# The prologue, solve and router steps of one software-pipelined loop put in another order, three of them in another turn

## The diff under test

ORDER is written anew for all engines. Of the larger moves: P.norm (the squared norm of the keys by TensorE, then on ScalarE Relu, Ln and Exp) went from the middle of the turn before to the start of the turn that uses it, between O.sq and O.red; R.xT went from the second half of the turn to a place between Q.T2 and P.cum; P.tokk and P.tokb went behind P.cum and Q.X3; P.lg went behind Q.W0, and Q.X3 ahead of O.yn; Q.X0 went ahead of Q.S0. R.put, R.cnt and R.xn are taken one turn earlier, F.load one turn earlier as well. The waits follow the order: P.tokk waits for R.xT's copy, P.lg for P.tokk's copy, and Q.W0 for O.yn. Every operation keeps its operands and shapes.

```diff
--- before.py
+++ after.py
...
-ORDER = """Q.S1:-1 O.sq:-1 P.lg:1 O.red:-1 Q.T2:0 P.tokb:0 O.yn:-1 P.tokk:0 R.xn:-2 Q.X3:0 P.cum:1 P.key:1 P.decay:1 P.ar:1
-P.bP:1 P.kP:1 Q.T3:0 P.g:1 F.stats:3 Q.W0:0 P.k:2 P.M:1 O.zT:-1 P.masks:1 P.rt:1 P.q:1 F.rstd:3 Q.A0:0 R.put:-3
-R.cnt:-3 P.r:2 Q.S0:0 Q.X0:1 P.vc:1 R.xT:-2 F.xn:3 P.norm:2 Q.T0:1 O.out:-1 F.load:4 O.add:-1 R.stats:-1 Q.W1:0
-R.lg:-2 R.rstd:-1 R.top:-2 P.v:2 P.lv:2 Q.X1:1 P.lwa:2 F.xT:3 Q.T1:1 F.xx:3 P.wup:2 Q.A1:0 P.vga:2 Q.X2:1""".split()
+ORDER = """Q.S1:-1 O.sq:-1 P.norm:1 O.red:-1 Q.T2:0 R.xT:-2 P.cum:1 Q.X3:0 O.yn:-1 P.key:1 P.ar:1 P.decay:1 P.tokk:0 P.kP:1
+P.tokb:0 P.bP:1 Q.W0:0 P.lg:1 Q.T3:0 P.g:1 P.k:2 P.M:1 O.zT:-1 P.rt:1 Q.A0:0 P.vc:1 P.masks:1 P.r:2 Q.X0:1 Q.S0:0
+R.lg:-2 R.top:-2 F.stats:3 F.load:5 Q.T0:1 O.out:-1 Q.W1:0 O.add:-1 F.rstd:3 R.stats:-1 P.q:1 R.rstd:-1 R.put:-2 P.v:2
+F.xn:3 Q.X1:1 R.cnt:-2 P.lv:2 P.lwa:2 Q.T1:1 F.xT:3 Q.A1:0 R.xn:-1 F.xx:3 P.vga:2 P.wup:2 Q.X2:1""".split()
...
         wgsq_ok wg_ps wgmax_ok wgln_ok wginv_ok wgn_ok wr_ps wr_ok up_in down_in stored ids_put issued biased res_ok
-        stats1_ok mom1_ok sd1_ok rstd1_ok lessm_ok xn_ok xT_ps xT_carry xT_ok xx_ok mix_ok k_ps kk_ok sq_ok r_ps v_ps
-        v_ok lv_ps lv_ok vd_ok lwa_ps lw_ok la_ok vga_ps a_ok t1_ok vg_ok vs_ok v2_ok wup_ps lg_ps lg_ok g_ps g_ok
-        cum_ps prod_ok invp_ok nrm_ps nmax_ok lnk_ok key_ok rt_ps rt_ok kP_ok tokk_ps tokk_ok tokb_ps tokb_ok vsum_ok
+        stats1_ok mom1_ok sd1_ok rstd1_ok lessm_ok xn_ok xT_ps xT_carry xT_ok xx_ok mix_ok k_ps kk_ok r_ps v_ps v_ok
+        lv_ps lv_ok vd_ok lwa_ps la_ok vga_ps a_ok vg_ok vs_ok v2_ok wup_ps sig_ok lg_ps lg_ok g_ps g_ok cum_ps prod_ok
+        invp_ok nrm_ps nmax_ok lnk_ok nrm_ok key_ok rt_ps rt_ok kP_ok bP_ok tokk_ps tokk_ok tokb_ps tokb_ok vsum_ok
...
                     pool.wait_ge(s["v_ok"], n)
-                    after(pool, "vc_ok", i)
...
                 elif step == "P.q":
-                    pool.wait_ge(s["v2_ok"], n)
...
                     act.wait_ge(s["kk_ok"], n)
-                    A.activation(ksq, kk, ACT.Square).then_inc(s["sq_ok"], 1)
+                    A.activation(ksq, kk, ACT.Square)
...
                     act.wait_ge(s["lwa_ps"], n)
-                    A.activation(low_w[0:64, :], ps[0:64, 1, 0:NT], ACT.Tanh).then_inc(s["lw_ok"], 1)
+                    A.activation(low_w[0:64, :], ps[0:64, 1, 0:NT], ACT.Tanh)
...
                         last = A.activation(pair(t1, h2), pair(iclr, h2), ACT.Identity, scale=head_of["k_a"][:, h2:h2 + 1], bias=less_k_a[:, h2:h2 + 1])
-                    last.then_inc(s["t1_ok"], 1)
+                    last
...
                     act.wait_ge(s["wup_ps"], n)
-                    A.activation(flat(sig_w), ps[:, 3, :], ACT.Sigmoid)
+                    A.activation(flat(sig_w), ps[:, 3, :], ACT.Sigmoid).then_inc(s["sig_ok"], 1)
...
                     act.wait_ge(s["lnk_ok"], n)
-                    A.activation(inv, inv, ACT.Exp, scale=-0.5, bias=lift)
+                    A.activation(inv, inv, ACT.Exp, scale=-0.5, bias=lift).then_inc(s["nrm_ok"], 1)
...
                     dve.wait_ge(s[f"rows_in{par}"], 32 * (i // 2 + 1))
+                    after(dve, "res_ok", i)
...
                 elif step == "P.k":
+                    after(dve, "lg_ps", i)
...
                 elif step == "P.key":
+                    dve.wait_ge(s["nrm_ok"], n)
                     V.tensor_tensor(kk, kk, inv, ALU.mult).then_inc(s["key_ok"], 1)
-                    dve.wait_ge(s["t1_ok"], n)
...
                 elif step == "P.kP":
+                    dve.wait_ge(s["invp_ok"], n)
+                    after(dve, "tokk_ps", i)
...
                     dve.wait_ge(s["key_ok"], 3 * i + 3)
-                    dve.wait_ge(s["invp_ok"], n)
-                    V.tensor_tensor(bP, bn, invp, ALU.mult)
+                    after(dve, "tokb_ps", i)
+                    V.tensor_tensor(bP, bn, invp, ALU.mult).then_inc(s["bP_ok"], 1)
                 elif step == "P.vc":
+                    dve.wait_ge(s["v2_ok"], n)
...
                     pe.wait_ge(s["mix_ok"], 6 * i + 5)
-                    pe.wait_ge(s["nmax_ok"], n)
+                    pe.wait_ge(s["kk_ok"], n)
+                    after(pe, "rt_ok", i)
+                    after(pe, "run_ok", i - 3)
...
                 elif step == "P.wup":
-                    pe.wait_ge(s["lw_ok"], n)
...
                         pe.wait_ge(s["weights_in"], 16 * 10)
-                    after(pe, "xT_ok", i + 2, 1 * SLABS)
+                    after(pe, "tokk_ok", i)
...
                     pe.wait_ge(s["lg_ok"], n)
-                    after(pe, "tokk_ok", i)
...
                 elif step == "P.cum":
-                    pe.wait_ge(s["vg_ok"], n)
+                    pe.wait_ge(s["sig_ok"], n)
...
                 elif step == "P.norm":
-                    pe.wait_ge(s["sq_ok"], n)
-                    after(pe, "rt_ok", i)
-                    after(pe, "run_ok", i - 4)
+                    pe.wait_ge(s["a_ok"], n)
...
                 elif step == "P.tokk":
-                    after(pe, "lg_ok", i + 2, 1 * SLABS)
+                    after(pe, "xT2_ok", i - 1)
...
                 elif step == "P.tokb":
-                    after(pe, "a_ok", i + 2, 1 * SLABS)
+                    after(pe, "nmax_ok", i + 2, 1 * SLABS)
...
                 elif step == "P.M":
-                    pe.wait_ge(s["kP_ok"], n)
+                    pe.wait_ge(s["bP_ok"], n)
...
                     pe.wait_ge(s["u_ok"], 4 * i + 1)
+                    after(pe, "sa_ok", 2 * i - 1)
...
                     pe.wait_ge(s["x_ok"], 4 * i + 1)
+                    after(pe, "s_ok0", i)
...
                 elif step == "Q.T3":
-                    pe.wait_ge(s["x_ok"], 4 * i + 4)
...
                 elif step == "Q.W0":
-                    pe.wait_ge(s["vc_ok"], n)
+                    pe.wait_ge(s["x_ok"], 4 * i + 4)
+                    after(pe, "yn_ok", i)
...
                 elif step == "R.lg":
-                    after(pe, "nmax_ok", i + 5, 1 * SLABS)
                     pe.wait_ge(s["xT2_ok"], n)
-                    after(pe, "run_ok", i)
...
                 elif step == "R.cnt":
-                    after(pe, "rt_ok", i + 5, 1 * SLABS)
...
                     mul(ps[:, 1, 0:CH * E], cst["before"], flat(onehot[:, 0:CH, :]), start=True, stop=False)
```

## The computation

```python
h = take(table, x) + bias
# attention: r, k, v, w, a, g are projections of token-shifted mixes of layernorm(h)
kk = k * k_k / max(norm(k * k_k over a head), 1e-12);  k = k * (1 + (a - 1) * k_a)
for each token:                                       # state S is 64 x 64 for a head
    sa = S @ (-kk)
    S  = S * w + outer(sa, kk * a) + outer(v, k)
    y  = S @ r
h = h + ((groupnorm(y) + (r . k . r_k) * v) * g) @ Wo
# experts
xn = layernorm(h); e = argmax(softmax(xn @ w_red @ wg_n.T)); score = max of it
h = h + score * (gelu(xn @ W1[e] + b1[e]) @ W2[e] + b2[e])
```

## Where the time went without the edit

| what | before |
|---|---|
| median of 3 | 596.59 us (586.34 to 600.31) |
| profiled execution | 586.34 us, span 584.5 us |
| granted TensorE clock, mean | 0.873 |
| TensorE matmul busy | 473.9 us, 81% of the span |
| VectorE / ScalarE / GpSimd busy | 310.7 / 295.0 / 206.6 us |
| stretch 110 to 410 us, TensorE | six starts of P.M (line 926), a turn each |
| ScalarE copy of 128x512 from PSUM (line 490) | mean 587 ns |

### Profiler output for the unedited kernel

The page is one execution under the profiler, slowest core; times in us unless marked ns, Lnnn a source line. Parts: engine busy times, 40 slices in busy tenths (PEclk is TensorE's granted clock), DMA queues, the critical chain, the costliest instruction groups (busy, mean ns, idle before and its releaser), DMA issues. The chain is left out here.

```text
span 584.5 us, 19330 instructions
## 1 busy us (share of the span) xinstructions
PE 473.9 (81%) x8501; PEld 367.1 (63%) x8501; DVE 310.7 (53%) x722; ACT 295.0 (50%) x516; POOL 206.6 (35%) x180
## 2 busy tenths in 40 slices
PE   0668999989999988698898997989553059999991
PEld 0437687877777776377687786878442026666670
DVE  4438585596695695379569656441124203333331
ACT  3585856757856855385783681241242024333330
POOL 3207354253353245035235234211031134545431
PEclk9967998999989999699999997655755569999997
DMA  6350000000000004000100100101980132332310
GB/s 213 116 207 3 19 3 21 3 3 21 3 3 21 2 4 53 5 3 12 31 2 3 39 2 3 38 4 43 185 351 36 41 90 74 99 101 90 101 55 19
DMA packets 11221, 31.05 MB, mean 53 GB/s; under 512 B 2361, under 2 KB 3387, under 8 KB 10882
## 3 DMA queue, kind: packets, MB, share of 16 engines
q1 hardware_dynamic: 6850, 18.57, 9.6%
q0 software_dynamic: 4288, 11.24, 7.4%
HBM read 22.47 MB, written 7.34 MB: 51 GB/s over the span
## 5 line engine op out<-in xcount | busy, mean ns | idle before, releaser
L542 DVE SCALAR_TENSOR_TENSOR arena<-arena 128x256 f32<-128x256 f32 x96 | 50.6, 576 | 11.0 <-PE ps L860 10.4
L1180 PE MATMUL ps<-arena 128*128 x92 | 45.2, 614 | 0.3 <-issue 0.3
L1197 PE MATMUL ps<-arena 128*128 x184 | 43.8, 379 | 0.8 <-ACT arena L490 0.8
L331 POOL DMA_INDIRECT out<-arena x23 | 22.9, 995 | 55.6 <-DVE arena L779 55.6
L817 PE MATMUL ps<-arena 128*128 128x256 f32 x128 | 36.2, 431 | 5.6 <-issue 5.6
L810 PE MATMUL ps<-arena 128*128 128x256 f32 x128 | 37.5, 445 | 3.0 <-DVE arena L542 2.5
L769 DVE TENSOR_TENSOR arena<-ps,arena 128x512 f32<-128x512 f32 x23 | 15.9, 692 | 39.4 <-PE ps L1180 39.4
L1197 PEld LDWEIGHTS ps<-arena 128*128 128x128 f32 x184 | 33.1, 190 | 5.3 <-issue 1.5
L478 ACT COPY arena<-ps 128x256 f32<-128x256 f32 x23 | 8.6, 373 | 51.0 <-PE ps L1172 51.0
L817 PEld LDWEIGHTS ps<-arena 128*128 128x128 f32 x128 | 26.3, 216 | 10.8 <-issue 6.6
L810 PEld LDWEIGHTS ps<-arena 128*128 128x128 f32 x128 | 27.0, 220 | 8.5 <-issue 3.4
(11 more groups left out here) (273 smaller groups left out, 1282.8 us busy)
## 6 DMA issues: line engine op xcount, KB each, us to landing
arena<-W SPq DMA_DIRECT2D x16, 512.0 KB, 11.8
rows_of<-arena SPq DMA_DIRECT2D x8, 513.0 KB
arena<-b SPq DMA_DIRECT2D x1, 2048.0 KB, 20.5
arena<-W SPq DMA_DIRECT2D x4, 256.0 KB, 4.2
arena<-b SPq DMA_DIRECT2D x1, 1024.0 KB, 22.3
arena<-consts SPq DMA_DIRECT2D x1, 847.0 KB, 4.4
arena<-rows_of,arena POOLq DMA_INDIRECT x23, 3.5
out<-arena POOLq DMA_INDIRECT x23, 2.5
```

The lines of the kernel that those rows point to most:

```text
L331: pool.indirect_dma_start(out=out[:, :], out_offset=bass.IndirectOffsetOnAxis(ap=mine[:, q:q + 1], axis=0), in_=o_s[q % OB], in_offset=Non ...
L542: last = V.scalar_tensor_tensor(out=mix[j % 3][:, p, :], in0=xx[:, p].rearrange("p b t -> p (b t)"), scalar=mixed_by[MIXES[j]][:, p:p + 1] ...
L1180: last = mul(ps[:, 2 + q % 2, :], x_sT[q % 2][:, p, :], W1_sb[:, bass.ds(e * (2 * HID) + p * HID, HID)], start=p == 0, stop=p == 1)
L1197: last = mul(ps[:, 6 + q % 2, 0:C], hT[q % 2][:, m, :], W2_sb[:, bass.ds(e * (HC * C) + m * C, C)], start=m == 0, stop=m == HC - 1)
```

## Forecast, written ahead of the run

The prediction took TensorE as the loop's limit, idling behind ScalarE's longer row. A net 2.3 us a turn in six turns adds 14 us, some 2 us come back, and it gave 609 us, range 592 to 620.

## On the chip

Run time went up by 4.5%.

The changed kernel takes 618.67 us, the median of 12 runs (613.26 to 629.75), where the one before takes 592.18 us in 12 runs (586.34 to 600.31). The ratio is 1.045, with a 95% interval of 1.040 to 1.050: 4.5% slower. The profiled execution took 613.26 us, with a span of 611.5 us.

The account below looks back on a forecast made before the run.

Parts of the forecast that it names:

- ScalarE's row as the new limit at the start of a turn: Behind Q.S1, norm, O.red and R.xT's copy take 9.4 us in a row; TensorE idles about 4.1 us before P.tokk.
- P.M's old wait: In the loop, TensorE's wait for VectorE's key products, 1.8 us a turn, was to vanish behind the new gap.
- Idle time times six turns, as the measure of the loss: In the loop, 4.1 us idle less the old 1.8 makes 2.3 us a turn more; over six turns +14 us.
- What comes back: Some 2 us were to return from smaller waits and the router's earlier counting; the expert stage unchanged.
- The strongest way to the other side: Gap under 1 us, P.M's wait still gone: loop wins about 1.5 us a turn, near 584 us; over 2% faster 0.11.

## Afterwards

### Why the direction was right, the size too small, and most of the cause missed

The main cause of the measured 4.5%: the new order puts P.norm's activations (4.7 us on ScalarE, two table loads among them) at the start of the turn ahead of O.red (3.1 us) and of the copy of R.xT, for which TensorE's k-to-token transposes (P.tokk) wait, and puts F.rstd and R.rstd behind one another in a second place. TensorE stalls at both, and most of the loss is not the stalls but its granted clock, which stood at 0.85 instead of 0.96 over six turns of the loop (from the second to the eighth P.M). With both steps back in their old places the ratio fell from 1.045 to 1.016, in about equal parts (1.032 with P.norm alone back, 1.033 with F.stats and F.rstd alone back). With P.norm alone moved in the kernel before, the kernel became 7.0% slower; there the token transposes waited 4.0 us a turn for P.lg's sigmoid, which had come to stand behind the norm.

- **ScalarE's row as the new limit at the start of a turn: right.** The prediction had the copy of R.xT done 9.4 us behind the end of Q.S1, and TensorE idle for 4.1 us of these. In a turn at full clock it was 9.6 us, from 327.44 us to P.tokk's start at 337.03, and TensorE's idle time ahead of P.tokk was 4.46 us. P.M's old wait of 10.8 us in six turns went, as forecast.
- **Idle time times six turns, as the measure of the loss: wrong.** The forecast had 4.1 us of idle time in each turn. It was seen once in full at P.tokk, and in the first turn 4.0 us at Q.W0; in four turns P.tokk's stall was 1.2 to 1.9 us, since TensorE at 1.2 GHz took longer for the work ahead of it. The idle time of six turns rose by 5.9 us, the busy time for the same matmuls by 34.2 us. The step that failed is the one that gave TensorE's work its full-clock durations in the new order. That idle time and clock hang together is shown by a run in which nothing but filling was added, three unused matmuls a turn ahead of P.tokk, 17 us of work in all. In its first turn Q.W0's stall went from 4.0 to 1.4 us, the clock behind it from 0.51 to 1.00, and the work from Q.W0 to P.M from 11.6 to 7.1 us. Over six turns the granted clock was 0.89 for 0.85, and the ratio 1.029 for 1.045 (1.036 by the plain quotient of means).
- **The second stall: missed.** The prediction looked only at the start of the turn. F.stats and F.rstd also moved, so that F.rstd and R.rstd with four table loads (from 144.59 to 150.82 us in one turn) came ahead of P.lv's copy, and F.xT waited for that copy, 6.9 us in four turns. Right behind two of these stalls TensorE worked for 19.5 and 21.0 us at half clock. With F.stats and F.rstd back alone, the kernel took 607.63 us, ratio 1.033, and P.tokk's waits grew from 10.8 to 16.9 us: one stall hides part of the other.
- **What comes back: forecast too small.** The prediction gave 2 us for smaller waits and the router. Outside the six turns 13.1 us came back, 11.4 of them behind the eighth P.M. Nearly all of these lie ahead of the expert stage, in a stretch of 102.3 us that was 113.2: TensorE's idle time there fell by 6.1 us and its busy time by 4.8 us, at a granted clock of 0.63 instead of 0.58. Which moves did this was not tried, and part of it is only that P.M stands later in the turn now.
- **The strongest way to the other side** was a gap under 1 us at P.tokk, because ScalarE would start early or load fewer tables. It did neither: the norm began within 0.1 us of its matmuls' end, and ScalarE ran eleven more instructions than before, all of them table loads. The 584 us given for this way are 1.6 us under what its own terms make (1.5 us in each of six turns and the 2 us elsewhere, from 596.6).

That the predicted 609 us lies near the measured 618.67 is in part luck. The forecast stood on 596.59 us, the median of three executions of the kernel before, where twelve gave 592.18; as a change it was 12 us, and 26 us were measured. And its parts made up for one another: in the forecast the loop lost 14 us, all of it idle time, and 2 came back; in the trace it lost 5.9 us in idle time and 34.2 in busy time at the lower clock, and 13.1 came back.

The Trainium skill, "ScalarE: Activation LUTs", section "What ACT_TABLE_LOAD costs", puts a table load at about 1283 ns, and 1.28 us is what every row here shows.

Open: the 1.6% (0.6 to 2.6%) that stays with both steps back; why stalls of 1.5 us were followed by half clock at 265 us and not at 206 and 319; and whether filling F.xT's stall helps, since with both stalls filled the ratio was again 1.029, with an interval of 1.016 to 1.043. Putting P.norm back took 25.9 us off the six turns of the profiled execution and only 8.7 us off its span, since stalls and half clock came up ahead of them and behind.

### What to carry to other kernels

Where TensorE is the limit and runs without gaps, read its idle time and its granted clock stretch by stretch: a stall of 1.5 us was followed by 21 us at half clock here, and each of twelve stalls of 4.0 to 4.5 us by 3 to 13 us of it, so a stall can cost more than its length. Read the stretches ahead of the place that was changed and behind it too, since what is won in one can be lost in another. Before steps with table loads are moved next to each other on ScalarE, add up the row of them and look for the step of TensorE that waits for the first thing behind that row. Unused matmuls in a stall are a cheap test whether idle time costs clock.

### What the runs showed of the hardware

More work made the kernel faster: 18 matmuls of 128x512, 17 us at full clock, put into idle time of TensorE, took the ratio from 1.045 to 1.029, and in one turn the same work took 7.1 us at full clock instead of 11.6 us, most of them at half clock. And Ln and Exp one behind the other took a table load of 1.28 us each (at 329.31 and from 331.35 us in the same turn), so that alternating them in the norm, O.red, F.rstd and R.rstd costs eight loads, 10.2 us of ScalarE a turn.
